# Grouped attention in a fused layer: scores and weighting laid out by quadrants of 32 tokens, with helper work moved between engines

### What is the reference?

```python
def attn(x):                                  # x: (8, 1024, 512), 16 heads of 32
    qkv = (x @ W_qkv + b_qkv).reshape(B, N, 3, 16, 32)
    q, k, v = qkv[:, :, 0] * 32 ** -0.5, softmax(qkv[:, :, 1], axis=-1), qkv[:, :, 2]
    a = einsum('bnhd,bngd->bnhg', q, k)       # no softmax over the scores
    return einsum('bnhg,bngd->bnhd', a, v).reshape(B, N, 512)

def ternary_linear(x, w):                     # w_q is sign(w) where abs(w) > 0.5 mean(abs(w)), else 0
    x_norm = x / (sqrt(sum(x * x)) / sqrt(d) + 1e-8)
    return x_norm @ w_q.T

xn = layernorm(x)
out = x + attn(xn) + ternary_linear(gelu(ternary_linear(xn, w_up)), w_down)   # 512 -> 2048 -> 512
```

### What does the change do?

Before, K and Q were transposed by TensorE in pairs of heads and spread by DMA into tiles of octets of tokens; a score matmul gave 128 x 128 products for eight tokens, of which a mask (`blocks`) kept those within a token, and the high and the low half of the masked weights were multiplied by V. Now VectorE's transposes of 32 x 32 blocks turn Q and K (and V, as before), and DMA writes K and V into tiles that are zero outside the diagonal blocks of 32 tokens (`KX`, `VX`); they are the stationary operands, with 64 moving columns, for scores and weighting alike. Both results go to one PSUM tile `so` of two banks. ScalarE scales one part of the scores by `own`, which keeps a token's own half of each pair, and VectorE adds the other part. The cast of h's high half moves from VectorE to ScalarE, the sums of squares from VectorE and GpSimd to GpSimd alone, and the residual x comes by DMA where ScalarE had copied it.

The core of the diff follows; left out are buffers and semaphores (`hsq` has two buffers now, `H_ADDS` is 15), the constants, casts of K and V with new shapes, longer runs of removed lines (the functions stand above), and at the start a memset of `KX` and `VX` by GpSimd.

```diff
             def spread_k(s, i):
 
...
+                sp.wait_ge(klo_ready, 4 * s + i + 1)
+                wait_if_any(sp, sc_done, 4 * s + i)
+                for q in range(QUADS):
+                    rows = slice(32 * q, 32 * q + 32)
+                    sp.dma_start(KX[rows, :, 32 * q:32 * q + 32], K16[rows, i % 2]).then_inc(kx_in, 16)
+
+            def spread_v(s, i):
+
+                sp.wait_ge(vlo_ready, 4 * s + i + 1)
+                wait_if_any(sp, av_done, 4 * s + i)
+                for q in range(QUADS):
+                    rows = slice(32 * q, 32 * q + 32)
+                    sp.dma_start(VX[rows, :, 32 * q:32 * q + 32], V16[rows, i % 2]).then_inc(vx_in, 16)
 
...
             def turn_x(g, i, first=False):
 
                 pe.wait_ge(xlo_ready, 4 * g + i + 1)
-                if i >= 2:
+                if i >= 2 or not first:
                     pe.wait_ge(xT_ready, 4 * g + i - 1)
-                elif not first:
-                    pe.wait_ge(rows_out, 8 * g - 1 + i)
...
+            def scores(s, i):
+
+                pe.wait_ge(kx_in, 64 * (4 * s + i + 1))
+                pe.wait_ge(qlo_ready, 4 * s + i + 1)
+                wait_if_any(pe, o2_ready, 4 * s + i)
+                for n in range(OCT):
+                    for r in range(2):
+                        last = pe.matmul(so_oct[:, n], KX[:, r * OCT + n],
+                                         Q16[:, OCT * (i % 2) + n].rearrange("p r c -> p (r c)"),
+                                         start=(r == 0), stop=(r == 1))
                 last.then_inc(sc_done, 1)
 
...
+            def weigh(s, i):
+                pe.wait_ge(vx_in, 64 * (4 * s + i + 1))
+                pe.wait_ge(alo_ready, 4 * s + i + 1)
+                for n in range(OCT):
+                    for r in range(2):
+                        last = pe.matmul(so_oct[:, n], VX[:, r * OCT + n],
+                                         a16[:, n].rearrange("p r c -> p (r c)"),
+                                         start=(r == 0), stop=(r == 1))
                 last.then_inc(av_done, 1)
 
...
             def group(s, more, begun=False):
 
                 for n in range(4):
...
                     if begun and n == 1:
                         pe.wait_ge(wt_out, 32)
                     if n or not begun:
                         project(s, n, 0, 1)
-                    attend(turned=0, weighed=0)
+                    if n >= 2:
+                        weigh(s, n - 2)
                     if n or not begun:
                         up(s, 4 * n)
-                    attend(weighed=1, scored=0)
-                    if n or not begun:
                         project(s, n, 1, 0)
-                    attend(turned=1, weighed=2, scored=1)
-                    if n or not begun:
                         up(s, 4 * n + 1)
-                    attend(weighed=3)
                     project(s, n, 2, 2)
-                    attend(scored=2)
+                    if n >= 1:
+                        scores(s, n - 1)
                     up(s, 4 * n + 2)
-                    attend(scored=3)
                     up(s, 4 * n + 3)
 
...
+                fill = {(0, 3): (weigh, 2), (1, 1): (scores, 3), (2, 0): (weigh, 3)}
                 turned = {(2, 1): 0, (2, 6): 1, (3, 2): 2, (3, 5): 3}
                 for i in range(TILES):
                     for g in range(PAIRS):
                         down(s, i, g)
-                        for piece, tile, j in fill[i].get(g, ()):
-                            piece(s, tile, j)
+                        if (i, g) in fill:
+                            piece, tile = fill[i, g]
+                            piece(s, tile)
                         if i == 0 and g == 5:
                             turn_sums(s)
                         if more and (i, g) in turned:
                             turn_x(s + 1, turned[i, g])
 
...
+            def k_turn(s, i):
+
+                dve.wait_ge(kn_ready, 4 * s + i + 1)
+                wait_if_any(dve, klo_ready, 4 * s + i)
+                dve.transpose(kt.rearrange("p (n g u) -> p g n u", n=OCT, g=HEADS),
+                              kr.rearrange("p g (n u) -> p g n u", u=2)).then_inc(kt_ready, 1)
+
             def q_first(s, i):
+                wait_if_any(dve, qt_ready, 4 * s + i)
+                proj_to(qr, s, i, 1, 0, q_gain)
+                dve.wait_ge(proj_out, 12 * s + 3 * i + 2)
+
                 wait_if_any(dve, qlo_ready, 4 * s + i)
-                proj_to(qr.rearrange("p h d -> p (h d)"), s, i, 1, 0, q_gain)
+                dve.transpose(qt.rearrange("p (n u h) -> p h n u", n=OCT, u=2),
+                              qr.rearrange("p (h n u) -> p h n u", h=HEADS, u=2)).then_inc(qt_ready, 1)
 
...
+            def attention(s, i):
+
+                dve.wait_ge(s1_ready, 2 * (4 * s + i + 1))
+                wait_if_any(dve, alo_ready, 4 * s + i)
+                for u in range(2):
+                    last = dve.scalar_tensor_tensor(out=af[:, :, u], in0=so_part[:, :, 0, u], scalar=own[:, u:u + 1],
+                                                    in1=s1[:, :, u], op0=ALU.mult, op1=ALU.add)
+                last.then_inc(af_ready, 1)
+
+            def h_low(s, p):
+
                 dst = [hT[:, part, 2 * p:2 * p + 2].rearrange("p a b -> p (a b)") for part in range(2)]
-                if p == 0:
-                    wait_if_any(dve, down_done, 4 * s)
-                dve.wait_ge(gelu_done, 16 * s + 2 * p + 2)
-                dve.tensor_scalar(dst[0], hp, H_SCALE, None, ALU.mult).then_inc(hhi_ready, 1)
                 dve.wait_ge(hhi_ready, 8 * s + p + 1)
-                dve.scalar_tensor_tensor(out=dst[1], in0=hp, scalar=H_SCALE, in1=dst[0],
+                dve.scalar_tensor_tensor(out=dst[1], in0=hf[:, p % 2], scalar=H_SCALE, in1=dst[0],
                                          op0=ALU.mult, op1=ALU.subtract).then_inc(hlo_ready, 1)
 
...
             def out_turn(s, i):
 
-                dve.wait_ge(o0_ready, 8 * s + 2 * i + 2)
-                dve.transpose(o1.rearrange("p (n d) -> p n d", n=OCT), o0[:, :, 0]).then_inc(o1_ready, 1)
                 dve.wait_ge(o1_ready, 4 * s + i + 1)
-                dve.transpose(o2.rearrange("p (h n u) -> p h n u", h=HEADS, u=2),
-                              o1.rearrange("p (n h u) -> p h n u", h=HEADS, u=2)).then_inc(o2_ready, 1)
+                wait_if_any(dve, o3_ready, 4 * s + i)
+                dve.tensor_tensor(o2.rearrange("p (h n u) -> p n u h", h=HEADS, u=2), so_part[:, :, 0],
+                                  o1.rearrange("p (n u h) -> p n u h", n=OCT, u=2), ALU.add).then_inc(o2_ready, 1)
+                dve.wait_ge(o2_ready, 4 * s + i + 1)
+                wait_if_any(dve, xo_ready, 4 * s + i)
+                dve.transpose(o3, o2).then_inc(o3_ready, 1)
 
             def add_x(s, i):
-                dve.wait_ge(res_ready, 4 * s + i + 1)
-                dve.wait_ge(o2_ready, 4 * s + i + 1)
-                dve.scalar_tensor_tensor(out=xres[:, i], in0=o2, scalar=o_unit, in1=xres[:, i],
+                dve.wait_ge(res_in, 16 * s + 16)
+                dve.wait_ge(o3_ready, 4 * s + i + 1)
+                dve.scalar_tensor_tensor(out=xres[:, i], in0=o3, scalar=o_unit, in1=xres[:, i],
                                          op0=ALU.mult, op1=ALU.add).then_inc(xo_ready, 1)
 
...
             def group(s, more):
                 for n in range(4):
-                    def mask_quarter(j):
-                        if n >= 2:
-                            mask(s, n - 2, j)
                     k_first(s, n)
-                    mask_quarter(0)
+                    if n:
+                        h_low(s, 2 * n - 1)
+                    if n >= 2:
+                        out_turn(s, n - 2)
                     k_sum(s, n)
-                    mask_quarter(1)
                     q_first(s, n)
-                    h_parts(s, 2 * n)
-                    mask_quarter(2)
-                    h_squares(s, 2 * n)
+                    if n >= 2:
+                        add_x(s, n - 2)
+                    k_turn(s, n)
                     v_first(s, n)
...
+                    if n:
+                        attention(s, n - 1)
+                    h_low(s, 2 * n)
+
+                h_low(s, 7)
                 if more:
                     ln_stats(s + 1, 0)
+                    ln_stats(s + 1, 1)
+                out_turn(s, 2)
                 sum_squares(s)
-                mask(s, 2, 2)
-                if more:
-                    ln_stats(s + 1, 1)
-                mask(s, 2, 3)
-                out_turn(s, 1)
                 if more:
                     ln_var(s + 1)
-
-                mask(s, 3, 0)
+                add_x(s, 2)
                 h_gains(s)
                 final(s, 0)
-                mask(s, 3, 1)
                 if more:
                     ln_scale(s + 1)
                     proj_gains(s + 1)
                     normalise(s + 1, 0)
                     normalise(s + 1, 1)
```

(152 more changed lines are left out.)

242 lines of the change are left out of this document (51 added, 191 removed).

### What does the profiler show before the change?

One profiled execution on the slowest core, in us unless ns is written; L12 is line 12 of the kernel. 1 busy time (PEld: TensorE's weight loads), 2 busy tenths in 40 slices (PEclk: granted clock), 3 DMA queues, 4 the chain that ended last, 5 costly groups with the idle time before them and its releaser, 6 DMA issues.

```text
span 1804.4 us, 32772 instructions
## 1 busy us (share of the span) xinstructions
PE 1641.7 (91%) x11328; PEld 848.7 (47%) x11328; DVE 1409.4 (78%) x2018; ACT 1083.0 (60%) x1520; POOL 996.1 (55%) x872
## 2 busy tenths in 40 slices
PE   1989989899898999989899898998989999898998
PEld 0644444444444444444444444444444444444444
DVE  6787786878878687796878868677796878868686
ACT  4774756647566574655746566574656646566473
POOL 2266473655737456473654737456473654737455
PEclk9999999999999999999999999999999999999999
DMA  7031322303223131321313223041321313223032
GB/s 297 13 82 48 71 59 58 61 32 81 52 64 58 32 84 47 70 52 42 73 42 78 50 67 61 23 90 44 76 52 35 76 47 70 58 58 68 25 59 59
DMA packets 310014, 113.43 MB, mean 63 GB/s; under 512 B 274016, under 2 KB 274016, under 8 KB 309472
## 3 DMA queue, kind: packets, MB, share of 16 engines
q1 hardware_dynamic: 309984, 113.04, 27.1%
HBM read 29.10 MB, written 16.78 MB: 25 GB/s over the span
## 4 chain that ended last, share of the span: by engine, by line
issue 28%; POOL 27%; PE 19%; DVE 19%; ACT 7%; POOLq 0%; DMA 0%; DVEq 0%; ACTq 0%
POOL region L1102 10%; PE ud L402 8%; PE proj L331 5%; DVE region L675 5%; POOL region L1113 4%; POOL region L1097 4%; DVE region L684 4%; PE ud L348 3%; ACT region L887 3%; DVE region L622 3%; POOL region L1087 2%; POOL region L1091 2%; POOL region L1078 2%; POOL xs L1073 1%; DVE region L654 1%
## 5 line engine op out<-in xcount | busy, mean ns | idle before, releaser
L331 PE MATMUL proj<-wq,xT 128*128 128x512 f16 x2304 | 530.6, 380 | 20.9 <-issue 20.9
L402 PE MATMUL ud<-wdT,region 128*128 128x512 f16 x2048 | 499.1, 379 | 0.0
L348 PE MATMUL ud<-xT,wuT 128*128 128x512 f16 x2048 | 478.8, 379 | 2.0 <-ACT region L887 2.0
L1102 POOL TENSOR_TENSOR region<-region 128x512 f16<-128x512 f32 x256 | 327.7, 1285 | 85.3 <-ACT region L924 84.5
L331 PEld LDWEIGHTS proj<-wq,xT 128*128 128x128 f16 x2304 | 223.3, 98 | 282.4 <-issue 23.7
L348 PEld LDWEIGHTS ud<-xT,wuT 128*128 128x128 f16 x2048 | 193.3, 98 | 206.3 <-ACT region L887 3.8
L924 ACT CAST region<-region 128x512 f16<-128x512 f32 x256 | 159.1, 621 | 216.5 <-DVE region L664 216.5
L1113 POOL TENSOR_TENSOR region<-region 128x512 f32<-128x512 f32 x112 | 142.5, 1272 | 234.2 <-DVE region L684 234.2
L675 DVE TENSOR_SCALAR region<-region 128x1024 f16<-128x1024 f32 x128 | 134.2, 1049 | 167.7 <-ACT region L887 167.7
L402 PEld LDWEIGHTS ud<-wdT,region 128*128 128x128 f16 x2048 | 183.6, 98 | 163.3
L677 DVE SCALAR_TENSOR_TENSOR region<-region 128x1024 f16<-128x1024 f32 x128 | 210.5, 1644 | 4.4
(11 more groups left out here) (132 smaller groups left out, 2155.5 us busy)
## 6 DMA issues: line engine op xcount, KB each, us to landing
region<-region SPq DMA_DIRECT2D x384, 128.0 KB, 3.4
x_next<-in_L_attn_x_dram SPq DMA_DIRECT2D x16, 1024.0 KB, 5.3
region<-region SPq DMA_DIRECT2D x256, 64.0 KB, 2.0
out_dram<-region SPq DMA_DIRECT2D x64, 256.0 KB, 2.0
region<-in_L_ffn_w_up_dram SPq DMA_DIRECT2D x4, 1024.0 KB, 15.7
region<-in_L_ffn_w_down_dram SPq DMA_DIRECT2D x4, 1024.0 KB, 14.9
region<-in_L_attn_W_qkv_dram SPq DMA_DIRECT2D x4, 768.0 KB, 8.8
bias<-in_L_attn_b_qkv_dram SPq DMA_DIRECT2D x1, 768.0 KB, 12.2
```

Source lines behind the costliest of these rows:

```text
L331: last = pe.matmul(proj[n % 2][:], xT[:, part, c, i * P:(i + 1) * P], wq16[:, wpart, c, col * C:(col + 1) * C], start=(k == 0), stop=(k == ...
L348: last = pe.matmul(ud[f % 2][:], wuT[:, c, f * P:(f + 1) * P], xT[:, part, c, :], start=(c == 0 and part == 0), stop=(c == CC - 1 and part ...
L402: last = pe.matmul(ud[i % 2][:], hT[:, part, f, i * P:(i + 1) * P], wdT[:, f, :], start=(f == 0 and part == 0), stop=(f == FC - 1 and part ...
L1102: pool.tensor_tensor(a_lo[:, 4 * j:4 * j + 4].rearrange("p a b -> p (a b)"), af[:, j % 2], a_hi[:, 4 * j:4 * j + 4].rearrange("p a b -> p ...
```

### How long did it take before?

| | |
|---|---|
| time, median of 3 | 1806.9 us (1806.63 to 1807.2) |
| the profiled execution, and its span | 1806.13 us, 1804.4 us |
| TensorE matmuls busy | 1641.7 us, 91% |
| VectorE | 1409.4 us, 78% |
| ScalarE | 1083.0 us, 60% |
| GpSimd | 996.1 us, 55% |
| granted TensorE clock | full in all 40 slices |
| DMA packets | 310014, of these 274016 under 512 B; 113.43 MB |
| DMA queue, share of 16 engines | 27.1% |

### What was predicted before the run?

The prediction took TensorE to bound the kernel: 1806.9 us, less 58 of its work, less 111 of waits before scores, plus 96 of new waits, gives 1734 us, range 1660 to 1790.

### What happened to the run time?

Run time went down by 5.9%.

The changed kernel takes 1699.5 us (median of 4 runs, 1699.27 to 1699.78), the kernel before 1806.8 us (1806.55 to 1807.2) beside it: a ratio of 0.9406, 95% interval 0.939 to 0.9422, so 107.3 us less. The profiled execution spans 1697.7 us.

What follows compares the result with a forecast made beforehand.

Steps and rivals of the forecast that it cites:

- TensorE bounds the kernel: Whole kernel: TensorE is busy for nine tenths of the span, so only its own work and its waits count.
- TensorE's work, 58 us less: Each group loses 11.0 us of score batches, weighing batches and turns, gains 7.4 us of 64-column matmuls: net 3.6 us.
- The waits that go: Before the scores: TensorE's 111.0 us idle, nearly all for VectorE's mask as one PSUM tile passes in quarters, goes.
- the other two terms: TensorE's own work, 58 us less in all, and new waits before weighings, 96 us more.
- The new waits, 96 us: Before weighings: the new chain from scores must fit behind a whole tile and misses, losing 6 us per group.
- two waits of 1 us each: Loop over projections: the chain from scores to weighing misses by about 1 us twice a group.
- the last weighing: Down projection: last tile's attention stands behind the next group's layer norm on VectorE, 4 us lost; over 10 us risks slower.
- More and smaller DMA packets off the path: DMA: more, smaller packets have about an iteration of slack and should stay off the path; no time added.

### Why was the prediction right, and which term was mis-sized?

The forecast was 1734 us, faster, with a range of 1660 to 1790; the time is 1699.5 us. Direction and range held, and the gain came out half as large again as forecast, 107 us against 73.

**The main cause** is read from TensorE alone, which bounds both kernels. Over the 15 groups between the first and the last reduction of the sums of squares the kernel before takes 1632.0 us and the changed kernel 1533.2, 98.8 us less. The two traces were counted from start to start, each distance against the usual one of its kind of matmul (0.216 us for a wide one). By this count TensorE's own work is 51.6 us less, mainly because 64 transposes per group are gone; the time lost where it stops for another engine falls from 137 to 70 us; and 22 us of low clock are new.

**What took the stops away is not what the prediction named.** It said that TensorE waits 111.0 us for VectorE's masks because one PSUM tile of scores is handed back and forth in quarters, and it gave the moves of the work on h no term. With only these moves, the cast of h's high half to ScalarE and the sums of squares to GpSimd, and with the old attention and its quarters kept, the kernel took 1747.4 us, 58.9 us less than before, and these waits fell to 35.9 us. By the same count TensorE's work is as long as before, and its stops fall from 137 to 83 us. So two thirds of the waits came from what stood between two masks in VectorE's list. That all 111.0 us would go was right; the reason held for a third of them at most.

**The new attention is the other half.** With it, and the work on h left on VectorE, the kernel took 1756.1 us, 50.5 us less than before. That needed one more edit, which neither kernel has: GpSimd's sum of squares put behind its subtractions. Without it the kernel took 1820.2 us (the median of three executions, without a longer one at a lower clock), more than before. So the new attention gave nothing by itself as long as VectorE kept the work on h and GpSimd its order, and that 58.9 and 50.5 add up nearly to the 107.3 us of both does not show that the two are independent. This half is nearly all TensorE's own work: by the count over 15 groups the kernel of 1756.1 us has 52 us less work than before and 17 us less lost at stops, but 26 us of low clock more; and the 64 transposes per group, put back into the changed kernel as bare work, cost 45.5 us. The residual x, which now comes by DMA, was not tried alone.

**That TensorE bounds the kernel** was right: it was busy for 91% of the span and is for 94%, and of 57 us of transposes added to it 45.5 showed in the time. That a fifth did not was no part of the argument: the next waits swallowed it.

**TensorE's work, 58 us less,** was right in its prices: the 51.6 us over 15 groups are 55 over 16. The small matmuls of the new attention were put at 0.23 / 8 us each from batches of eight, and batches of 32 show 0.93 / 32 = 0.029 us. The Trainium skill (TensorE: Matmul & The Clock Gate, "Wait — 56ns, not 53.3ns?") gives N / 2.4 GHz plus about 2.5 ns between starts at full clock, 215.7 ns for 512 columns, and 29 ns for 64 as an estimate from it. The trace agrees, with 29 ns and with 3.45 / 16 = 0.216 us.

**The waits that go** were the term that was mis-sized. The prediction took away the 111.0 us listed before the scores; what the old stops cost is about 146 us. A listed wait begins where the pipelined matmul ahead of it is held to end, not where its last slot of issue ends. The kernel before, TensorE's timeline:

```profile
861.12 2.75 PE L331 MATMUL proj<-wq,xT 128*128 128x512 f16 x12
864.58 0.41 PE L374 MATMUL sc<-region 128*128 128x128 f16 x4 [0.70 <-DVE region L664]
```

Twelve wide matmuls take 2.59 us from start to start where nothing waits, so the scores could have started at 863.71 and started at 864.58: 0.87 us lost where 0.70 are listed. The view of TensorE's waits counts such stops, over the 15 groups between the first and the last reduction:

```profile
PE sc L374 <- DVE region L664: 101.8, 120, 1.5
PE ov L385 <- ACT region L918: 7.7, 15, 0.5
```

All stops of the two traces, counted from start to start in this way over the same 15 groups, give 137 us lost at 165 stops in the kernel before, 26 us more than is listed, and 70 us at 45 stops in the changed kernel, 7 us more than is listed: 0.16 us more for each. For 16 groups the 137 us are about 146 us, an estimate. The prediction had 111.0 in their place: it left out the unlisted part and the 7.7 us of waits for ScalarE's copies. These 35 us are the difference between forecast and time, 34.5 us; the other two terms were off by 3 and 2 us, against each other.

**The new waits, 96 us,** were nearly right in size and not in their parts. Listed are 55.4 us before weighings and 9.6 us before the sums of squares, and 22 us of low clock come on top, 1.6 us in each of 14 groups: 87 us, and 94 with the 7 us that are not listed. In the projections one weighing waits 0.8 us, where two waits of 1 us each were forecast; the 0.6 us before the sums of squares were not forecast. At the last weighing 4 us were forecast, and it costs 4.3: with that weighing put four steps of the down projection later, the kernel took 1630.6 us, 68.9 us less, 4.3 us per group in the mean of 16; the last group has no such wait. That the two numbers are so near is luck. Of the 4.3 us, 2.80 are the listed wait and the rest is the low clock behind it, which the prediction did not think of. The place was right: it put the wait down to the next group's layer norm, which stands ahead of the last tile's attention in VectorE's list. ScalarE's timeline of the changed kernel in this place:

```profile
848.39 0.59 ACT L833 COPY region<-so 128x512 f32<-128x512 f32 x1 [1.57 <-PE so L333]
860.02 0.62 ACT L767 CAST xs<-xf 128x512 f16<-128x512 f32 x1 [11.05 <-DVE xf L544]
860.55 0.84 ACT L821 ACTIVATE region<-so,own 128x256 f32<-128x256 f32 x2
```

And VectorE's:

```profile
861.42 0.88 DVE L604 SCALAR_TENSOR_TENSOR region<-so,own,region 128x256 f32<-128x256 f32 x2 [0.97 <-ACT region L821]
```

The scores of the last tile are done by about 855.6 us. Their copy (L821) stands in ScalarE's list behind the cast of the next group's x (L767), for which ScalarE idles until VectorE has normalised x, at about 860.0 us. So the copy starts 5 us late on an idle engine. But VectorE's own part (L604) comes behind the same normalisation in its list, and it waits only 0.97 us for the copy. So moving that one line alone can give back about 1 us per group at most by this trace, and VectorE's list holds the rest; neither was tried.

**More and smaller DMA packets off the path** was right: nearly twice as many under 512 B, a queue share of 29.2% after 27.1%, 3.0 us to landing, and no listed wait of TensorE ends on a DMA.

### What carries over to other kernels?

Where engines work through lists in order, ask for each item who waits for what stands behind it: one sum of squares placed ahead of two subtractions on GpSimd cost 64 us, in a kernel where VectorE delivered its input late, and a cast ahead of a copy on ScalarE held VectorE up by 0.97 us where the last tile's attention was due. An item whose input comes late from another engine belongs behind those that are ready. Moving work off an engine whose list another engine waits for can be worth as much as a new layout: 58.9 us here. Price a stop of TensorE above what is listed as idle, 0.16 us more each here; and one long wait can cost a stretch of low clock besides, so spread the slack that is left: moving one batch by four steps gave 69 us, nearly two thirds of what the whole change gave.

### What did the runs show of the hardware that was not expected?

- The clock. The kernel before, with 118.7 us of waits for masks and copies, none over 1.5 us in the 15 groups counted above, was granted the full clock. The changed kernel, with 65 us of waits of which one in every group but the last is about 2.80 us, fell to 0.52 for 3.5 us behind that one, which is the 1.2 GHz level, and has 0.985 over the span. The length of the wait alone does not decide it. In 14 of 15 groups the clock fell behind this wait; in the first group of the same execution the wait was longer, 3.08 us, and the clock stayed at 1.00, with the same 28 wide matmuls ahead of it:

```profile
140.51 6.21 PE L351 MATMUL ud<-wdT,region 128*128 128x512 f16 x28
149.80 1.09 PE L333 MATMUL so<-region 128*128 128x64 f16 x32 [3.08 <-POOL region L965]
150.73 1.03 PE L351 MATMUL ud<-wdT,region 128*128 128x512 f16 x4
```

  The Trainium skill (TensorE: Matmul & The Clock Gate, the part on the HAM clock gate) has the array at 1.2 GHz when it has been idle and at 2.4 GHz when busy, with 426.7 ns between starts of 512 columns at the lower level. The trace agrees on the levels: four such matmuls took 1.68 us behind the wait of another group, at a granted clock of 0.50, 420 ns each, and the four above took 0.86 us. Over the kernel the low clock costs 22 us of 1700, 1.3%.
- VectorE's 32 x 32 transposes of 128 x 512 float32 depend on the access pattern of the output. Q's (L586 of the changed kernel), which reads in order and writes single elements scattered, takes 1048 ns. K's (L577), which reads in order and writes scattered pairs, takes 676 ns; V's first one (L594), in order on both sides, and its second (L596), which reads scattered, take 711 ns each.
- GpSimd's subtraction for V takes 1968 ns in the mean in the changed kernel (L961), with the shape and types of K's (L956), which takes 1163. It goes with what VectorE runs at the same time. Where VectorE's subtraction for h (L612) ran beside it for over 0.9 us, in 49 of 64 cases, it took 2.14 us in the median; where the two ran together for 0.3 to 0.6 us, in the other 15, it took 1.40 us. In the two kernels with the work on h back on VectorE it took 1.15 and 1.16 us where the two did not meet. That one slows the other was not tested by moving either.
